# Output weights' low parts made on POOL, the inverse's work area cleared early, masks moved behind the V blocks, weight loads issued ahead of the gathers

**Profile.** One profiled execution on the slowest core, in us unless ns is written; L12 is line 12 of the kernel. 1 busy time (PEld: TensorE's weight loads), 2 busy tenths in 40 slices (PEclk: granted clock), 3 DMA queues, 4 the chain that ended last, 5 costly groups with the idle time before them and its releaser, 6 DMA issues.

```text
span 843.1 us, 15476 instructions
## 1 busy us (share of the span) xinstructions
PE 772.1 (92%) x5688; PEld 450.2 (53%) x5688; DVE 576.3 (68%) x1401; ACT 468.3 (56%) x1078; POOL 381.4 (45%) x415
## 2 busy tenths in 40 slices
PE   2989498998989999989999998998789999999998
PEld 1455276746557656647674655765234444444443
DVE  5899968778887878795878888567865444454400
ACT  3667736654876664684765587657743333333200
POOL 4387887577783654785455777113320000000000
PEclk9989799998999998998999999999999999999999
DMA  7320121321021040003023001075872412222111
GB/s 217 126 88 16 50 65 45 119 63 35 2 70 59 30 151 26 1 0 124 11 101 91 10 1 36 6 229 149 184 185 71 138 50 72 78 63 62 39 51 37
DMA packets 59953, 62.21 MB, mean 74 GB/s; under 512 B 30407, under 2 KB 45116, under 8 KB 59878
## 3 DMA queue, kind: packets, MB, share of 16 engines
q1 hardware_dynamic: 53270, 44.45, 18.7%
q0 software_dynamic: 4224, 13.11, 5.3%
q10 hardware_dynamic: 2384, 3.67, 1.2%
HBM read 33.69 MB, written 19.73 MB: 63 GB/s over the span
## 4 chain that ended last, share of the span: by engine, by line
PE 60%; DVE 24%; issue 5%; POOL 4%; ACT 3%; DMA 3%; SPq 0%; DVEq 0%; POOLq 0%; ACTq 0%
PE bank L665 14%; PE pd L2013 7%; PE pd L2012 7%; PE pd L2011 7%; DVE bank L1154 5%; DVE inv L1160 5%; DVE cv L1071 3%; PE bank L751 3%; PE bank L832 2%; PE bank L742 2%; PE bank L884 2%; POOL rn L1654 1%; PE bank L860 1%; PE pg L1997 1%; DVE BA L1247 1%
## 5 line engine op out<-in xcount | busy, mean ns | idle before, releaser
L665 PE MATMUL bank<-x_parts,w 128*128 128x512 f16 x576 | 137.0, 397 | 1.5 <-DVE x_parts L1028 1.5
L2081 DVE TENSOR_TENSOR hh<-sg,pu 128x512 f32<-128x512 f32 x64 | 44.0, 687 | 92.6 <-ACT sg L2050 91.0
L665 PEld LDWEIGHTS bank<-x_parts,w 128*128 128x128 f16 x576 | 57.7, 102 | 72.8 <-issue 14.1
L1963 POOL DMA_DIRECT2D yr<-y_attn x16 | 8.8, 553 | 189.9 <-DMA out<-yr 189.8
L665 PE MATMUL bank<-w,x_parts 128*128 128x384 f16 x384 | 71.4, 340 | 4.4 <-ACT gate L1398 4.2
L2050 ACT ACTIVATE sg<-pg 128x512 f32<-128x512 f32 x64 | 38.0, 594 | 64.6 <-PE pg L1998 64.5
L1071 DVE SCALAR_TENSOR_TENSOR cv<-raw,taps,cv 128x512 f32<-128x512 f32 x72 | 55.1, 832 | 0.0
L665 PEld LDWEIGHTS bank<-w,x_parts 128*128 128x128 f16 x384 | 36.9, 101 | 34.0 <-ACT gate L1398 6.2
L1654 POOL TENSOR_TENSOR rn<-t,mhalf 128x6 f32<-128x6 f32 x16 | 22.8, 1422 | 65.4 <-DVE t L1240 65.4
L1414 ACT ACTIVATE raw<-bank 128x512 f32<-128x512 f32 x48 | 28.3, 589 | 37.1 <-PE bank L665 35.1
L1154 DVE TENSOR_TENSOR bank<-bank,inv 128x60 f32<-128x60 f32 (+32 forms) x184 | 47.1, 285 | 2.2
(11 more groups left out here) (305 smaller groups left out, 2045.4 us busy)
## 6 DMA issues: line engine op xcount, KB each, us to landing
xr<-in_x SPq DMA_DIRECT2D x16, 256.0 KB, 2.6
y_attn<-xr SPq DMA_DIRECT2D x16, 256.0 KB, 2.3
down_rows<-inv SPq DMA_DIRECT2D x8, 512.0 KB, 5.5
yr<-y_attn POOLq DMA_DIRECT2D x16, 256.0 KB, 2.9
out<-yr SPq DMA_DIRECT2D x16, 256.0 KB, 2.4
xb<-in_x SPq DMA_DIRECT2D x3, 1024.0 KB, 5.2
xn_hi<-x_parts POOLq DMA_DIRECT2D x4, 512.0 KB
xn_lo<-x_parts POOLq DMA_DIRECT2D x4, 512.0 KB
```

The lines of the kernel that those rows point to most:

```text
L665: ins = nc.tensor.matmul(out, a, b, start=first and i == 0, stop=last and i == 2)
L2081: v.tensor_tensor(hh[:, i % 2, :], sg[:, i % 2, :], pu[i % 2][:], ALU.mult).then_inc(h_ready, 1)
```

**Old kernel.**

| | us |
|---|---|
| device time, median of 3 runs (lowest to highest) | 850.69 (849.61 to 852.54) |
| the profiled execution's own time | 844.82 |
| its span in the profile | 843.1 |
| busy PE / DVE / ACT / POOL over the span | 772.1 / 576.3 / 468.3 / 381.4 |
| 60 to 80 us: PE / DVE / ACT / POOL busy of 20 | 18.85 / 19.27 / 15.50 / 16.10 |
| 80 to 100 us: the same | 11.25 / 19.11 / 17.46 / 17.75 |

**Task.**

```python
def gated_delta_rule(q, k, v, g, beta):          # 6 heads, dk 64, dv 128
    q = l2norm(q) * dk ** (-0.5); k = l2norm(k)
    def _step(S, xs):
        S = S * exp(gt)
        delta = (vt - kt @ S) * bt
        S = S + outer(kt, delta)
        return S, qt @ S
...
q, k, v = (short_conv(x @ W, conv_w) for each of q, k, v)     # 4 taps, then silu
o = gated_delta_rule(q, k, v, g, beta)
o = o * rsqrt(mean(o * o) + EPS) * norm_weight
y_attn = (o * silu(x @ Wg)).reshape(t, 768) @ Wo
...
gate_w, up_w, down_w = (spline_reconstruct(cp) for each)      # Catmull-Rom of control points
inter = silu(xn @ gate_w.T) * (xn @ up_w.T)
out = x + y_attn + inter @ down_w.T
```

**Change tried.** In the first stage only, five things move. The output weights' two pieces are scaled in place by ScalarE, which then rounds the scaled copy to the high part, and POOL subtracts one from the other for the low part (before: one ScalarE operation and one DVE operation for each, among the scores). The inverse's work area `tin` is cleared by POOL at the start of the program, not by DVE just before the inverse. POOL's masks of chunks 0 to 2 come behind the six V blocks, with that of chunk 3. The square of the last query block comes behind the masked decays. And SyncE issues the loads of pieces 4 to 7 in one go, ahead of both halves of the gathers (before: pieces 4 and 5, half the gathers, pieces 6 and 7, the other half).

```diff
@@ -364,6 +364,7 @@
         self.nw_ready, self.nega_ready, self.coef_hi, self.coef_lo = (
             sem("nw_ready"), sem("nega_ready"), sem("coef_hi"), sem("coef_lo"))
         self.cleared, self.diag_cleared = sem("cleared"), sem("diag_cleared")
+        self.wo_scaled, self.wo_hi_done, self.wo_lo_done = sem("wo_scaled"), sem("wo_hi_done"), sem("wo_lo_done")
 
         self.pieces = [(A.Wk, 0, 0), (A.Wq, 0, KD)]
         self.pieces += [(A.Wg, 384 * i, 2 * KD + VD + 384 * i) for i in range(2)]
@@ -462,6 +463,22 @@
             act.wait_ge(self.nw_ready, 1)
         scale = W_SCALE if i < len(self.pieces) else self.nw_s[:]
         self.nc.scalar.activation(hi, src, ACT.Copy, scale=scale).then_inc(self.hi_done, 1)
+
+    def output_piece_high(self, act, i):
+        act.wait_ge(self.staged[i % NSTG], 16 * (i // NSTG + 1))
+        src, hi, _ = self.parts(i)
+        if i == len(self.pieces):
+            act.wait_ge(self.small_in, self.SMALL)
+            self.nc.scalar.activation(self.nw_s[:], self.nw[:], ACT.Copy, scale=W_SCALE).then_inc(self.nw_ready, 1)
+            act.wait_ge(self.nw_ready, 1)
+        self.nc.scalar.activation(src, src, ACT.Copy, scale=self.nw_s[:]).then_inc(self.wo_scaled, 1)
+        act.wait_ge(self.wo_scaled, i - len(self.pieces) + 1)
+        self.nc.scalar.activation(hi, src, ACT.Copy).then_inc(self.wo_hi_done, 1)
+
+    def output_piece_low(self, pool, i):
+        pool.wait_ge(self.wo_hi_done, i - len(self.pieces) + 1)
+        src, hi, lo = self.parts(i)
+        self.nc.gpsimd.tensor_tensor(out=lo, in0=src, in1=hi, op=ALU.subtract).then_inc(self.wo_lo_done, 1)
 
     def decay_rates(self, act):
 
@@ -944,7 +961,7 @@
             pe.wait_ge(prep.lo_done, 3)
             decay_products(s0)
             local(s0, range(NPAIR, NQK))
-            pe.wait_ge(prep.lo_done, 9)
+            pe.wait_ge(prep.wo_lo_done, 2)
             for r in range(nst - 1):
                 s, b = At(None, r + 1), At(None, r)
                 for c in range(NCH):
@@ -1130,8 +1147,12 @@
                     dve.wait_ge(downs.down_stored, 32 * s.idx())
                 if s.idx() >= 2:
                     dve.wait_ge(samples.kept, 16 * (s.idx() - 1))
-                dve.wait_ge(t32_step, step(v.memset(tin, 0.0)))
-                cleared = step(v.memset(tin[:, 0:SUB * SUB:SUB + 1], 1.0))
+                if s.first():
+                    t32.next()
+                    cleared = t32.next()
+                else:
+                    dve.wait_ge(t32_step, step(v.memset(tin, 0.0)))
+                    cleared = step(v.memset(tin[:, 0:SUB * SUB:SUB + 1], 1.0))
                 dve.wait_ge(diag_ready, s.val(NCH, NCH))
                 loaded = step(v.transpose(wide[:].rearrange("p (j i) -> p i j", j=SUB), diag[:].rearrange("p c i -> p i c")))
                 query_scales(s)
@@ -1277,8 +1298,8 @@
                     scores(s, c)
                     if c == 0:
                         key_scales(s)
-                    if s.first() and c < NSTG - 1:
-                        prep.piece_low(dve, NSTG + 1 + c)
+                    if s.first() and c == 0:
+                        prep.piece_low(dve, NSTG + 1)
                     if c < NCH // 2:
                         k_tokens(s, 2 * c)
                         k_tokens(s, 2 * c + 1)
@@ -1439,6 +1460,8 @@
                 ps, d = out_of(u)
                 if n == 0:
                     act.wait_ge(nk_ready, s.val(1, 1))
+                    if s.first():
+                        act.wait_ge(prep.wo_lo_done, 2)
                 for c in range(NCH):
                     ins = sc.activation(V[:, c, n, :], ps[:, 128 * c:128 * c + 128], ACT.Copy, scale=nk[:, ch(c, n):ch(c, n) + 1])
                 ins.then_inc(d, 1)
@@ -1506,6 +1529,9 @@
                         decays(s)
                 gates(s, 0, 0)
                 gates(s, 0, 1)
+                if s.first():
+                    prep.output_piece_high(act, NSTG + 2)
+                    prep.output_piece_high(act, NSTG + 3)
                 silu(s, NQK - 2)
                 silu(s, NQK - 1)
                 for c in range(NCH):
@@ -1514,8 +1540,8 @@
                         decay_exps(s)
                     if c >= 2:
                         take_diagonals(s, c - 2)
-                    if s.first() and c < NSTG - 1:
-                        prep.piece_high(act, NSTG + 1 + c)
+                    if s.first() and c == 0:
+                        prep.piece_high(act, NSTG + 1)
                 take_diagonals(s, NCH - 2)
                 if s.first():
                     raw_out(s, NQK)
@@ -1708,21 +1734,30 @@
                 masked_g(s, 1)
                 if s.idx() == 1:
                     samples.gather(pool, range(13, 14))
+                if s.first():
+                    prep.output_piece_low(pool, NSTG + 2)
                 square(s, NQK - 2)
-                square(s, NQK - 1)
+                if not s.first():
+                    square(s, NQK - 1)
                 for c in range(2, NCH):
                     masked_g(s, c)
                     if s.idx() == 1:
                         samples.gather(pool, range(12 + c, 13 + c))
+                    if s.first() and c == 2:
+                        prep.output_piece_low(pool, NSTG + 3)
+                if s.first():
+                    square(s, NQK - 1)
                 ready(pool, ("sums",), s)
                 g_.tensor_tensor(out=nk[:], in0=sums[:, 3 * NCHH:4 * NCHH], in1=P.phalf[:, 0:NCHH],
                                  op=ALU.pow).then_inc(nk_ready, 1)
-                for c in range(NCH - 1):
-                    mask_weights(s, c)
+                if not s.first():
+                    for c in range(NCH - 1):
+                        mask_weights(s, c)
                 halo(s, NQK)
                 for n in range(NQK, NBLK):
                     add_taps(s, n)
-                mask_weights(s, NCH - 1)
+                for c in range(0 if s.first() else NCH - 1, NCH):
+                    mask_weights(s, c)
                 if s.first():
                     pool.wait_ge(prep.cleared, 1)
                 pool.wait_ge(a_masked, s.val(NCH, NCH))
@@ -1754,6 +1789,9 @@
             prep.constants(pool)
             g_.memset(diag[:], 0.0).then_inc(prep.diag_cleared, 1)
             g_.memset(W[:], 0.0).then_inc(prep.cleared, 1)
+            g_.memset(tin, 0.0).then_inc(t32_step, 1)
+            pool.wait_ge(t32_step, 1)
+            g_.memset(tin[:, 0:SUB * SUB:SUB + 1], 1.0).then_inc(t32_step, 1)
             ln_scale(s0)
             spill(s0)
             local(s0)
@@ -1810,12 +1848,10 @@
             prep.load_decay_weights(sp)
             prep.load_small(sp)
             prep.pad_control_points(sp)
-            for i in range(NSTG, NSTG + 2):
+            for i in range(NSTG, 2 * NSTG):
                 prep.load_piece(sp, i)
-            prep.gather_control_points(sp, 0)
-            for i in range(NSTG + 2, 2 * NSTG):
-                prep.load_piece(sp, i)
-            prep.gather_control_points(sp, 1)
+            for half in range(2):
+                prep.gather_control_points(sp, half)
             prep.load_control(sp)
             downs.load_powers(sp)
             samples.load_constants(sp)
```

**After the run.** Run time went up by 0.61%.

| | before | after |
|---|---|---|
| device time, median (lowest to highest, runs) | 847.97 us (845.28 to 852.54, 20) | 852.70 us (850.18 to 855.91, 20) |
| ratio, 95% interval | | 1.0061 (1.0046 to 1.0076) |
| span of the profiled execution | 843.1 us | 851.2 us |
| busy PE / DVE / ACT / POOL | 772.1 / 576.3 / 468.3 / 381.4 us | 772.5 / 577.2 / 472.1 / 386.7 us |

The change costs 0.61%, 4.7 us between the medians. The busy times hardly move, so the loss is waiting. The profiled pair lies 8.1 us apart, more than the medians, as the profiled execution of the kernel before (844.82 us) was quicker than any of its 20 timed ones.

What follows compares the result with a forecast made beforehand. DVE was taken to bound the first stage; late control points start the inverse 1 us later, not 4 earlier, while POOL's delay of 1 to 2 us runs beside it to the end: 851.9 us, range 849.0 to 855.0.

Steps and rivals of the forecast that it cites:

- the second cause: First stage, POOL: three more masks behind the V blocks delay the copies into W by 1 to 2 us, reaching the end.
- DVE's scores end near 66 us: First stage, DVE: losing two low parts, about 4 us in all, would let the scores end near 66 us.
- the V blocks start some 2 us sooner, the copies come at about 106 us: First stage, POOL: V blocks 2 us sooner, then three more masks at 1.81 us each; copies about 106 against 104.59 us.
- The cost of a mask: First stage, POOL: each of the three masks moved behind the V blocks takes 1.81 us.
- POOL's delay: First stage: copies into W come 1 to 2 us late; POOL's 24 us of spline work carries this to the next stage's scales.
- the control points: First stage, SyncE's gathers: control points land near 71.8 us, 2 us after DVE starts on them now; inverse 1 us later.
- the clearing on POOL: First stage, ahead of the inverse: taking the clearing with its waits off DVE saves about 1.0 us.
- The rival: Gathers end no later, inverse starts 4 us sooner, masks find room: about 847.5 us; faster had chance 0.18.
- the main line: SyncE's first gather goes out 3.5 us later, less 1.0 us for loads no longer issued between the halves.

**Why the prediction's range held the time and its sum was too small.**

The prediction said 851.9 us where the first three runs of before had 850.69, that is 1.2 us slower, most likely within 0.3% (0.54; a greater loss had 0.28); measured is 0.61% slower (ratio 1.0061, 1.0046 to 1.0076; medians 852.70 against 847.97 us). The direction that it leaned to and the engine that it named as the second cause were right; the size was not, and two of its steps failed. That 851.9 lies so near the measured 852.70 us is luck: those three runs were 2.7 us above the median of 20, and the forecast loss of 1.2 us counted from 847.97 would have given 849.2. (DVE is VectorE, POOL GpSimd; the V blocks are the value projections, whose taps ScalarE works out and POOL sums; the control points are the spline's, which SyncE gathers by 60 small transfers and DVE turns into coefficients just ahead of the inverse.)

**The main cause.** In the first stage POOL's work after the V blocks forms one queue: masks, the copies of the inverses into W, 24 us of spline work, then the layer-norm scale that the next stage waits for. In the kernel before this queue had about 4.3 us of waits in it (2.58 for the inverse, 1.71 for a transfer). The change put three more masks into it (5.5 us), out of a place ahead of the V blocks where POOL now stood idle for 5.75 us, and began it 4.7 us later, so the scale came 6.1 us late (139.49 against 133.38 us) and DVE waited 5.45 us for it. With the masks alone put back ahead of the V blocks the changed kernel took 848.56 us, ratio 1.0018 (1.0000 to 1.0035): 0.43 of the 0.61%. With the masks alone moved in the kernel before no loss was measured (ratio 1.0004, 0.9981 to 1.0027), since there the queue began at 98.9 us and the waits absorbed them. So most of the loss takes both, the masks and the late start.

**Step that failed: DVE's scores end near 66 us.** The prediction took two low parts, about 4 us, from DVE and let the rest stand as it was. The scores (the products inside a chunk) ended at 72.7 us, 2.7 later than before. The low parts went to POOL, at 47.92 and 57.28 us, and beside them and the masked decays and the square behind them DVE's own operations grew: six convolution steps from 6.83 to 9.67 us, a 24-column operation from 0.17 to 1.68, another low part from 1.76 to 2.91. These three alone give 5.5 us back. With the output weights' pieces made as before and all else as changed they took 6.83, 0.17 and 1.76 us again, so the low parts on POOL are what stretched them. In the Trainium skill, the page "SBUF — State Buffer", section "Who interferes with whom", says that a VectorE instruction with two SBUF inputs contends with a GpSimd instruction that reads SBUF, and that the shared ports are an exclusive lock; the trace agrees for the convolution steps and the low part, which read two SBUF tensors each (9.67 against 6.83 us, 2.91 against 1.76).

**Step that failed: the V blocks start some 2 us sooner, the copies come at about 106 us.** It hung on the first one: TensorE turns to the V blocks behind the scores, at 70.78 us against 66.09. ScalarE began the V blocks' taps at 75.71 us against 71.58, POOL's masks began at 104.86 and the copies at 112.29 us. The cost of a mask was right: 1.81 us assumed, 7.29 for four. So the term of the sum that was mis-sized is POOL's delay, 1 to 2 us forecast and 6.1 measured at the next stage's scale. That the inverse's and POOL's delays would run side by side, and that POOL's spline work carries its own to the next stage, was right.

**Right, but not what bound: the control points.** They were forecast to land near 71.8 us; their load was issued at 69.55 us and took 2.4, which is 71.95. But the scores had become so late that DVE's spline work did not wait for them. The inverse's start was forecast 1 us later and came 0.47 us later.

**Put at nothing: the clearing on POOL.** The prediction took about 1.0 us off ahead of the inverse and asked no price for it. At the start of the program the clearing made the first stage's layer-norm scale 0.5 us late (10.41 against 9.90 us), and all later work starts from that scale. In the four profiled kernels with this clearing it came at 10.41 to 10.79 us, in the three without at 9.89 to 9.90.

**Missed in the other direction: what late control points cost where they do bind.** With the order of the loads alone changed the kernel took 850.86 us, ratio 1.0047 (1.0023 to 1.0071), and with the clearing moved as well 851.70 us, 1.0066 (1.0035 to 1.0098), where the prediction's sum gives 1 us. A start 1.9 us later moves DVE's spline work into POOL's tap sums, and each operation of 0.28 us that falls on one takes 1.3: four of them in the profile with both moved, and the inverse starts 4.0 us late instead of 1. With the loads alone the one profile, the quickest of ten, has a single such operation and an inverse 1.6 us late, so that this is the whole of that loss is argued, not shown. In the changed kernel the loss does not arise, because the scores end later, so that DVE does not wait for the control points, and POOL's tap sums, too, begin later there (77.12 us), when DVE's spline work is over. That is why taking the low parts back from POOL did not help (853.22 us, ratio 1.0069, 1.0047 to 1.0091): it took away one delay and brought in the other.

**The rival.** The prediction's way to a faster kernel needed the gathers to end no later; they ended 2.7 us later, as the main line said.

What stays open: the 0.18% that is left with the masks back was not taken apart, no kernel undid both the masks and the order of the loads, and the square's new place and ScalarE's second operation for each output piece were never changed alone.

**What to carry to other kernels.**

An operation that moves to another engine is not free there even if that engine idles: look at what runs beside it on the engine that was to be relieved, and whether that grows when the two overlap (here six steps from 6.83 to 9.67 us). Before work is put behind a stage, add up the waits in that engine's queue down to the next thing others wait for (here 4.3 us): up to that sum it costs little, beyond it the next stage is late, and another part of the same change may use up the slack first. Parts of a change do not add: here the new order of the loads cost about 0.5% by itself and next to nothing in the whole change, because another part had moved the work that it collides with, and undoing that part brought the loss back, so that the time stayed where it was.

**What the runs showed of the hardware that was not expected.**

A DVE operation of 128x128 elements with two SBUF inputs takes 0.28 us alone and 1.24 to 1.39 us when it falls on a POOL sum of 1.26 to 1.59 us: it ends just behind that sum (in the kernel with clearing and loads moved one ended at 74.85 us, the sum at 74.70). So a chain of 18 such small operations that started 1.9 us later handed on 4.0 us later, though the clearing behind it, about 1 us, was gone. In the Trainium skill, "SBUF — State Buffer", section "Who interferes with whom", calls the port pair that the two engines share an exclusive lock; this row agrees.

A clearing on POOL can hold a small DVE operation as well: in the changed kernel an operation with one tensor input of 128x4 elements at 9.44 us took 0.68 us where it took 0.17 before, and ended at 10.12 us, with POOL's clearing of the work area (10.09).

Issuing the 60 small gathers took 42.75 us of SyncE's queue, 0.71 us each, whether the weight loads stood among them or ahead (21.39 and 21.55 us for the halves before).
